# Attention's row maxima: turned by two-byte transfers through memory instead of TensorE transposes and a ScalarE copy

## The chip, the cores and the metric

The kernel runs on one core of a Trainium2 chip: TensorE (matrix products and transposes), VectorE, ScalarE, GpSimd, SyncE, which issues most of the transfers, and 16 DMA engines that carry them out. The metric is the device time of one execution in microseconds (us).

## The reference

A tokenizing layer, attention over 8 batches of S = 3264 tokens (3136 from the image, 128 of text), and a feed-forward part with a selection of tokens. The change touches attention alone: 8 heads of size 8, 4 key heads (each is used by two query heads), a causal mask and a softmax.

```python
k = jnp.repeat(k, GROUPS, axis=1)
scores = jnp.einsum('bhqd,bhkd->bhqk', q, k) / jnp.sqrt(jnp.float32(HD)).astype(q.dtype)
causal = jnp.triu(jnp.full((s, s), -jnp.inf, dtype=scores.dtype), k=1)
scores = scores + causal
attn = jax.nn.softmax(scores.astype(jnp.float32), axis=-1).astype(q.dtype)
out = jnp.einsum('bhqk,bhkd->bhqd', attn, v)
```

## The kernel before

The softmax subtracts each query's exact maximum. To do so the kernel computes every score twice.

The work is cut into 112 units (`UNITS`): 8 batches, 7 tiles of queries (`Q_TILES`, tile 0 with 256 queries, tiles 1 to 5 with 512, tile 6 with 448), 2 groups of 4 heads. A unit is passed in steps, one for each block of 128 keys that its queries may see; there are 1568 steps (`STEPS`). A unit of tile 6 has 25 or 26 of them, one of tile 0 has 2.

In a step TensorE makes the scores of the 4 heads as keys x queries (line 1120, two pairs of heads, each score tile in one of three PSUM banks, `S_RING`). ScalarE takes the exponential of each (line 1080) and frees its bank. On diagonal blocks GpSimd clears the masked corner (line 1039). Then TensorE multiplies with the values (line 1144).

The maximum enters as two more rows of the queries: `q_rows` holds 48 rows of queries for each head and, in rows 48 and 49, the maximum as a bf16 high part and a bf16 rest. The matching rows of `k_rows` hold -1, so that the score product itself subtracts the maximum.

Those maxima come from a first pass over the same products, with queries on the partitions: line 861 (and line 868, the mask on the diagonal) writes `max_scores`, VectorE reduces it (line 913). These products of a unit are spread between the steps of earlier units (`slots_at`), so that the last stands `place[AHEAD]` score columns, less the unit's own length, before the unit's first step. With AHEAD = 6 that is a long lead for a unit of a small tile and some 8 or 9 steps for one of tile 6. When a unit's last maximum is there, VectorE joins the parts (line 879) and GpSimd splits the result into high part and rest (lines 1022 and 1024, `max_split`, with queries on the partitions).

Now the maxima must lie along a row, for each head one partition. TURN_STEPS = 2 steps after the step of the last product, TensorE turns up to four blocks of `max_split` (line 844) into the next of the three score banks, ScalarE copies the bank to `max_rows` (line 1062, for tile 6 also line 1064) between the two pairs of exponentials of that step, and SyncE sends it with two transfers (four for tile 6, lines 949 and 952) into `q_rows`. TensorE waits for these (`rows_set`) before a unit's first score. Units 0 to 5 are turned in a loop ahead of this one, by VectorE; the rest, 106 units, in the main loop.

The order on each engine is written out by hand. SyncE handles one list, `transfers`, sorted by score columns passed: maxima of a unit, or a finished unit's reload of queries for the next batch and store of its outputs (`store`, four buffers).

Of the kernel before, what the change touches and what calls it, by code (L numbers as in the profile page):

```python
# [13 lines left out]
BF16 = mybir.dt.bfloat16  # L14
# [3 lines left out]
P = 128  # L18
# [641 lines left out]

def attention(nc, q_terms, k_terms, v_blocks, masks, heads_out):

    with ExitStack() as ctx:
# [46 lines left out]
        with nc.Block(no_gpsimd_drain=True) as block:  # L710
# [28 lines left out]
        high_ready = sem("max_high_parts_ready")  # L739
        bank_read = sem("score_banks_read")  # L740
        s_ready = sem("scores_ready")
        p_masked = sem("probs_masked")
# [4 lines left out]
        step_sems = [*keys_loaded, *unit_loaded, max_ready, max_used, chain, split_ready, rows_copied, *rows_set,  # L747
                     row_max_ready, high_ready, bank_read, s_ready, p_masked, p_used, o_ready, o_copied, *o_stored]

# [51 lines left out]
        order = [op for ops in slots_at for op in ops]  # L801
        TURN_STEPS = 2
        last_max_step = {u: max(k for k, ops in enumerate(slots_at) if MAX_OPS[u][-1] in ops) for u in range(AHEAD, NU)}
        turn_step = {u: last_max_step[u] + TURN_STEPS for u in range(AHEAD, NU)}
        turned_at = [[u for u in range(AHEAD, NU) if turn_step[u] == k] for k in range(len(STEPS))]
        turned_last = [u for u in range(AHEAD, NU) if turn_step[u] >= len(STEPS)]


        score_bank, turned_bank = {}, {}
        banks = 0  # L810
        for k in range(len(STEPS)):
            for s in range(GH):
                if s == GKV:
                    for u in turned_at[k]:
                        turned_bank[u] = banks
                        banks += 1
                score_bank[k, s] = banks
                banks += 1
        for u in turned_last:
            turned_bank[u] = banks  # L820
            banks += 1
# [114 lines left out]
        def rows_by(u, base):  # L936

            return 16 * MAX_PARTS * sum(2 if unit(n)[1] == QT - 1 else 1 for n in range(base, u + 1) if n % 2 == u % 2)

        def maximum_rows(sp, u, base):  # L940
            g, t = unit(u)
            if base == 0:
                sp.wait_ge(rows_copied, copies_by(u, base))
            else:
                sp.wait_ge(bank_read, turned_bank[u] + 1)
            whole = width[t] // P * P
            for part in range(MAX_PARTS):
                to = q_rows[HEAD_ROWS + part:P:HALF, g, :, begin[t]:begin[t] + width[t]]
                sp.dma_start(to[:, :, 0:whole],
                             max_rows[part * GH:(part + 1) * GH, u % 2, 0:whole]).then_inc(rows_set[u % 2], 16)  # L950
                if whole < width[t]:
                    sp.dma_start(to[:, :, whole:],
                                 max_rows[part * GKV:(part + 1) * GKV, u % 2, whole:whole + P]).then_inc(rows_set[u % 2], 16)

        with nc.Block(no_gpsimd_drain=True) as block:
# [21 lines left out]
        with nc.Block(no_gpsimd_drain=True) as block:  # L977
            @block.sync
            def _(sp):
# [8 lines left out]
                def reload(u):  # L988
                    g, t = UNITS[u]
                    sp.wait_ge(s_ready, score_bank[first_step[u + 1] - 1, GH - 1] + 1)  # L990
                    load_queries(sp, u // BU + 1, g, t, unit_loaded[u % BU])
# [23 lines left out]
            def _(pool):  # L1015
                def split_maxima(u):
                    blocks = -(-width[unit(u)[1]] // P)
                    high = max_split[:, u % 2, 0:blocks, 0, :]
                    pool.wait_ge(row_max_ready, u - AHEAD + 1)
                    if u >= AHEAD + 2:  # L1020
                        pool.wait_ge(s_ready, turned_bank[u - 2] + 1)
                    nc.gpsimd.tensor_copy(high, row_max[:, u % 2, 0:blocks]).then_inc(high_ready, 1)  # L1022
                    pool.wait_ge(high_ready, u - AHEAD + 1)
                    nc.gpsimd.tensor_tensor(max_split[:, u % 2, 0:blocks, 1, :], row_max[:, u % 2, 0:blocks], high,
                                            ALU.subtract).then_inc(split_ready, 1)

                for k in range(len(STEPS)):
                    for u in range(AHEAD, NU):
                        if last_max_step[u] == k - 1:
                            split_maxima(u)  # L1030
                    if k not in DIAGONAL:
                        continue
                    u, j = STEPS[k]
                    o = j * P - begin[UNITS[u][1]]
                    keys = min(P, S - j * P)
                    for p in range(2):
                        pool.wait_ge(bank_read, score_bank[k, GKV * (p + 1) - 1] + 1)
# [8 lines left out]
            def _(act):  # L1046
# [6 lines left out]

                def copy_turned(u):
                    t = unit(u)[1]
                    n = turned_bank[u]
                    act.wait_ge(s_ready, n + 1)
                    if u >= AHEAD + 2:
                        act.wait_ge(rows_set[u % 2], rows_by(u - 2, AHEAD))
                    turned = scores[0:MAX_PARTS * GH, n % S_RING].bitcast(BF16)  # L1060
                    w = width[t] // P * P
                    last = nc.scalar.copy(max_rows[:, u % 2, 0:w], turned[:, 0:w])
                    if w < width[t]:
                        last = nc.scalar.copy(max_rows[0:MAX_PARTS * GKV, u % 2, w:w + P],
                                              turned[0:MAX_PARTS * GKV, w:w + P])
                    last.then_inc(bank_read, 1)

                for k, (u, j) in enumerate(STEPS):
# [5 lines left out]
                    for s in range(GH):  # L1074
                        if s == GKV:
                            for m in turned_at[k]:
                                copy_turned(m)
                        n = score_bank[k, s]
                        act.wait_ge(s_ready, n + 1)
# [3 lines left out]
                    if u >= 1 and k == first_step[u]:  # L1083
                        copy_out(u - 1)
                for m in turned_last:
                    copy_turned(m)
                copy_out(NU - 1)

            @block.tensor
            def _(pe):  # L1090
# [9 lines left out]

                def turn_rows(u):
                    n = turned_bank[u]
                    pe.wait_ge(split_ready, u - AHEAD + 1)
                    if n >= S_RING:
                        pe.wait_ge(bank_read, n - S_RING + 1)
                    turn(u, scores[0:MAX_PARTS * GH, n % S_RING].bitcast(BF16)).then_inc(s_ready, 1)

                def score_pair(k, p):
# [6 lines left out]
                    for v in range(GKV):  # L1115
                        n = score_bank[k, GKV * p + v]
                        if n >= S_RING:
# [10 lines left out]
                def outputs(k, part):  # L1128
# [4 lines left out]
                    if part == 0:  # L1133
                        pe.wait_ge(bank_read, score_bank[k, GH - 1] + 1)
                        if k in DIAGONAL:
# [19 lines left out]
                for k in range(len(STEPS)):  # L1155
# [5 lines left out]
                    if k >= 2 and not ends(k - 2):  # L1161
                        outputs(k - 2, 1)
                    for u in turned_at[k]:
                        turn_rows(u)
                    for op in ops[cut:]:
# [8 lines left out]
                outputs(len(STEPS) - 1, 0)  # L1174
                for u in turned_last:
                    turn_rows(u)
                outputs(len(STEPS) - 1, 1)
# [522 lines left out]
def program(nc, a, out):  # L1700

    def scratch(name, shape, dt=F32):
# [5 lines left out]
    v_blocks = scratch("v_blocks_dram", (B, GROUPS, P, KB * GKV * VW))  # L1708
    heads = scratch("heads_dram", (B, NH, HD + 1, S))
    inverse = scratch("inverse_dram", (B, NH, S))  # L1710
    weights = scratch("weights_dram", (B, S))
# [4 lines left out]
           (a["centre"], a["mean"], a["cos"], a["sin"], a["identity"]), h0, q_terms, k_terms, v_blocks)  # L1716
    attention(nc, q_terms, k_terms, v_blocks, a["masks"], heads)
    inverse_sums(nc, heads, inverse)
# [108 lines left out]
```

## Time and profile before

| | us |
|---|---|
| median of 3 runs | 4730.88 (4729.51 to 4734.19) |
| the profiled execution | 4728.16 |
| its span | 4726.4 |
| the attention's main loop in it, from 884 to 4363 | 3479 |

The profiled execution is 1.8 us longer than its span (what lies around the first and the last instruction) and lies 2.7 us below the median. PE is TensorE's products, PEld its loading of weights, DVE is VectorE, ACT ScalarE, POOL GpSimd, SPq the instructions of SyncE that issue transfers. A row of the timeline begins with its start and its duration; neighbouring instructions of one kind are merged into one row with their count, and pipelined products of a row overlap those of the next.

### The profile page before, as it was taken

How to read it: one execution, taken by the hardware profiler on the slowest of the kernel's cores; microseconds unless marked ns; L12 is line 12 of the kernel's file. 1: busy time of each engine (PE TensorE's matmuls, PEld its weight loads, DVE VectorE, ACT ScalarE, POOL GpSimd, SP SyncE). 2: the span in 40 equal slices, each digit the busy share in tenths (PEclk: the TensorE clock that was granted, in tenths of full speed). 3: DMA queues.
4: the chain of work that ended last, by engine and by line, in shares of the span. 5: the costliest groups of instructions: out<-in, count | busy, mean ns of one | idle time of the engine just before them, and what ended most of it. 6: DMA issues, size and time to landing. Idle time of an engine off the chain costs nothing. (4 is left out here: it accounts for less than half of the span.)

```text
span 4726.4 us, 104823 instructions
## 1 busy us (share of the span) xinstructions
PE 4304.1 (91%) x42578; PEld 1507.7 (32%) x42578; DVE 3802.8 (80%) x4206; ACT 3592.9 (76%) x7294; POOL 637.0 (13%) x1298
## 2 busy tenths in 40 slices
PE   7888884799999999999999999999999999999793
PEld 2333331233333333333333333333333333333222
DVE  3445545899989988998999899899989998993675
ACT  3444441489888988988898889888888988898581
POOL 1222221100010011001100100010011001000220
PEclk9999996699999999999999999999999999999895
DMA  4333323100010010001000100010010000000424
GB/s 136 93 101 102 91 65 110 35 10 9 6 41 9 9 25 22 9 6 38 11 9 6 41 9 7 8 41 9 6 38 11 9 6 7 4 3 4 110 79 117
DMA packets 136949, 171.29 MB, mean 36 GB/s; under 512 B 27164, under 2 KB 111780, under 8 KB 135700
## 3 DMA queue, kind: packets, MB, share of 16 engines
q1 hardware_dynamic: 133732, 159.83, 12.4%
q8 instruction: 338, 5.54, 0.5%
q10 hardware_dynamic: 2736, 4.76, 0.3%
q14 instruction: 143, 1.17, 0.1%
HBM read 98.02 MB, written 65.65 MB: 35 GB/s over the span
## 5 line engine op out<-in xcount | busy, mean ns | idle before, releaser
L913 DVE TENSOR_REDUCE part_max<-max_scores 128x2 f32<-128x1024 f32 (+3 forms) x3024 | 3165.8, 1106 | 308.6 <-PE max_scores L861 198.4
L1080 ACT ACTIVATE probs<-scores 128x512 f32<-128x512 f32 (+4 forms) x6272 | 2992.4, 537 | 405.3 <-PE scores L1120 308.3
L1144 PE MATMUL out_acc<-probs,v_keys 128*32 128x256 f32 (+2 forms) x23424 | 1782.1, 376 | 0.5 <-POOL probs L1039 0.4
L1120 PE MATMUL scores<-q_rows,k_rows 50*128 50x512 bf16 (+4 forms) x6272 | 1240.9, 352 | 33.6 <-ACT probs L1080 30.8
L861 PE MATMUL max_scores<-k_rows,q_rows 48*128 48x512 bf16 (+3 forms) x6272 | 1122.6, 369 | 158.5 <-DVE part_max L913 87.2
L861 PEld LDWEIGHTS max_scores<-k_rows,q_rows 48*128 48x128 bf16 x6272 | 297.7, 93 | 1223.5 <-DVE part_max L913 606.6
L1144 PEld LDWEIGHTS out_acc<-probs,v_keys 128*32 128x32 f32 x23424 | 461.5, 108 | 707.9 <-issue 608.8
L1120 PEld LDWEIGHTS scores<-q_rows,k_rows 50*128 50x128 bf16 x6272 | 482.1, 94 | 426.1 <-ACT probs L1080 250.9
L1039 POOL TENSOR_SCALAR_AFFINE_SELECT probs<-probs 128x256 f32<-128x256 f32 (+1 forms) x832 | 334.9, 404 | 1668.0 <-ACT probs L1080 1661.7
L571 ACT ACTIVATE gate<-gate_ps,b_sb 128x448 f32<-128x448 f32 x252 | 148.3, 631 | 287.1 <-PE gate_ps L484 266.1
L1022 POOL CAST max_split<-row_max 128x16 bf16<-128x16 f32 (+1 forms) x106 | 20.8, 197 | 1548.1 <-DVE row_max L879 1527.1
L868 PE MATMUL max_scores<-masks_sb 64*128 64x128 bf16 (+1 forms) x3264 | 208.8, 207 | 0.0
L625 DVE TENSOR_TENSOR gated<-gate,x_taps 128x448 f32<-128x448 f32 x168 | 106.3, 675 | 91.2 <-ACT gate L571 88.8
L868 PEld LDWEIGHTS max_scores<-masks_sb 64*128 64x128 bf16 (+1 forms) x3264 | 154.8, 98 | 40.2 <-issue 4.2
L625 DVE TENSOR_TENSOR gated<-gate,x_both 128x448 f32<-128x448 f32 x84 | 53.3, 656 | 129.5 <-ACT gate L571 129.4
L512 PE MATMUL token_ps<-gated,w3b_sb 128*128 128x448 f32 x168 | 88.7, 610 | 60.6 <-DVE gated L625 57.6
L1482 DVE RECIPROCAL rstd<-std 128x512 f32<-128x512 f32 (+1 forms) x28 | 85.9, 3067 | 37.1 <-ACT std L1400 37.1
L396 POOL TENSOR_TENSOR full<-rot 128x448 f32<-128x448 f32 (+1 forms) x64 | 68.7, 1075 | 330.7 <-DVEq L365 330.7
L1080 ACT ACT_TABLE_LOAD x1 | 1.3, 1283 | 123.7 <-PEq L754 123.7
L1408 ACT ACTIVATE hidden<-hidden_ps,ff_b_sb 128x512 f32<-128x512 f32 (+1 forms) x112 | 66.7, 646 | 36.3 <-PE hidden_ps L1351 36.0
L348 DVE RECIPROCAL rstd<-std 128x448 f32<-128x448 f32 (+1 forms) x32 | 86.3, 2697 | 7.5 <-ACT std L334 6.9
L1696 ACT COPY turned<-turned_ps 128x512 f32<-128x512 f32 (+1 forms) x28 | 16.2, 586 | 98.7 <-PE turned_ps L1685 77.6
(128 smaller groups left out, 2265.5 us busy)
## 6 DMA issues: line engine op xcount, KB each, us to landing
q_terms_dram<-q_st SPq DMA_DIRECT2D x168, 112.0 KB
q_rows<-q_terms_dram SPq DMA_DIRECT2D x160, 96.0 KB, 2.2
v_keys<-v_blocks_dram SPq DMA_DIRECT2D x16, 832.0 KB, 9.3
v_blocks_dram<-v_st SPq DMA_DIRECT2D x24, 512.0 KB, 3.7
x_taps<-in_x SPq DMA_DIRECT2D x96, 116.0 KB, 2.9
k_rows<-k_terms_dram SPq DMA_DIRECT2D x32, 306.0 KB, 6.5
k_terms_dram<-k_st SPq DMA_DIRECT2D x168, 56.0 KB
h_dram<-h SPq DMA_DIRECT2D x28, 224.0 KB, 1.9
```

The source lines that it names most:

```text
L348: nc.vector.reciprocal(rstd[:, 0:w], std[:, 0:w]).then_inc(rstd_ready, 1)
L512: last = nc.tensor.matmul(token_ps[:, 0:CT], w3b_sb[:, u - KS], gated[:, g % GATE_RING], start=False, stop=(u == UNITS_T - 1), skip_group_ ...
L571: nc.scalar.activation(gate[:, g % GATE_RING], gate_ps[:, g % 2, 0:CT], ACT.Sigmoid, bias=b2_sb[:, u:u + 1]).then_inc(sigmoid_ready, 1)
L625: nc.vector.tensor_tensor(gated[:, g % GATE_RING].rearrange("p (h w) -> p h w", h=IMG_ROWS), gate[:, g % GATE_RING].rearrange("p (h w) -> ...
L861: last = nc.tensor.matmul(max_scores[to:to + m, n % M_RING, v, 0:keys], q_rows[rows, g, p, q0:q0 + m], k_rows[rows, u // BU % KEY_RING, g, ...
L868: last = nc.tensor.matmul(max_scores[to:to + m, n % M_RING, v, keys - m + HALF * half:keys], masks_sb[rows, 1 + 2 * half, 0:m], masks_sb[r ...
L913: nc.vector.tensor_reduce(part_max[0:m, u % 2, i, :, p, c], max_scores[0:m, n % M_RING, :, 0:keys], AX_X, ALU.max).then_inc(max_used, 1)
L1039: nc.gpsimd.affine_select(block_probs, block_probs, [[0, GKV], [1, keys]], ALU.is_ge, 0.0, base=0, channel_multiplier=-1).then_inc(p_maske ...
L1080: nc.scalar.activation(probs[0:keys, k % P_RING, s, o:width[t]], scores[0:keys, n % S_RING, o:width[t]], ACT.Exp, scale=float(HD) ** -0.5) ...
L1120: nc.tensor.matmul(scores[0:keys, n % S_RING, o:width[t]], k_rows[rows, u // BU % KEY_RING, g, j * P:j * P + keys], q_rows[rows, g, p, beg ...
L1144: last = nc.tensor.matmul(out_acc[VW * s:VW * s + VW, lo:hi], v_keys[0:keys, u // BU % KEY_RING, g, j, v * VW:(v + 1) * VW], probs[0:keys, ...
L1482: nc.vector.reciprocal(rstd[:, m % 2, 0:w], std[:, m % 2, 0:w]).then_inc(rstd_ready, 1)
```

## The change

For units 6 to 111 the turn by TensorE and the copy by ScalarE go. Instead SyncE waits for the split (`split_ready`) and stores `max_split` as it is to a new tensor in memory, `max_split_dram` (two slots, for even and odd units), waits until this store has landed (`split_stored`), and reads it back column by column: for each of the two parts and the four heads of the group one load of as many elements as the tile has queries, each element two bytes, 16 bytes behind the last one, into one partition of `q_rows`. For tile 6 the last 64 queries of each head are a load of their own. GpSimd's split of a unit now waits for the store of the unit two before it rather than for that unit's turn. A unit's place in SyncE's list is one step earlier than before. The score banks are used by scores alone. Units 0 to 5 stay as they were.

```diff
-        transfers = [(began[min(turn_step[u] + 1, len(STEPS))], 0, u) for u in range(AHEAD, NU)]
+        transfers = [(began[last_max_step[u] + 2], 0, u) for u in range(AHEAD, NU)]
...
+        def turned_rows(sp, u, g, t, whole):
+
+            blocks = -(-width[t] // P)
+            sp.wait_ge(split_ready, u - AHEAD + 1)
+            if u >= AHEAD + 2:
+                sp.wait_ge(rows_set[u % 2], rows_by(u - 2, AHEAD))
+            sp.dma_start(split_out[u % 2, 0:blocks].rearrange("i p x -> p i x"),
+                         max_split[:, u % 2, 0:blocks].rearrange("p i a h -> p i (a h)")).then_inc(split_stored[u % 2], 16)
+            sp.wait_ge(split_stored[u % 2], splits_by(u))
+            for part in range(MAX_PARTS):
+                rows = split_out[u % 2].rearrange("i p x -> (i p) x")[:, part * GH:(part + 1) * GH]
+                for v, r in [(v, r) for v in range(GKV) for r in range(GKV)]:
+                    at = HEAD_ROWS + part + HALF * v
+                    to = q_rows[at:at + 1, g, r, begin[t]:begin[t] + width[t]]
+                    sp.dma_start(to[:, 0:whole], rows[0:whole, GKV * v + r][None],
+                                 allow_slow_non_contiguous=True).then_inc(rows_set[u % 2], 16)
+                    if whole < width[t]:
+                        sp.dma_start(to[:, whole:], rows[whole + HALF * r:whole + HALF * (r + 1), GKV * v][None],
+                                     allow_slow_non_contiguous=True).then_inc(rows_set[u % 2], 16)
...
                     if u >= AHEAD + 2:
-                        pool.wait_ge(s_ready, turned_bank[u - 2] + 1)
+                        pool.wait_ge(split_stored[u % 2], splits_by(u - 2))
...
-                        if s == GKV:
-                            for m in turned_at[k]:
-                                copy_turned(m)
...
-                    for u in turned_at[k]:
-                        turn_rows(u)
...
+    split = scratch("max_split_dram", (2, QB, P, MAX_PARTS * GH), BF16)
```

On TensorE, at the turn of unit 23 (in unit 22's steps), the order before is this: products of maxima (line 861), scores (1120) and outputs (1144) alternate, and the turn (844) stands between two half steps.

```order
L861 MATMUL max_scores<-k_rows,q_rows 128x512 x2
L1120 MATMUL scores<-q_rows,k_rows 128x512 x2
L1144 MATMUL out_acc<-probs,v_keys 32x256 x4
L861 MATMUL max_scores<-k_rows,q_rows 128x512 x2
L1120 MATMUL scores<-q_rows,k_rows 128x512 x2
L1144 MATMUL out_acc<-probs,v_keys 32x256 x4
L844 MATMUL scores<-masks_sb,max_split 8x128 x4
L861 MATMUL max_scores<-k_rows,q_rows 128x512 x2
L1120 MATMUL scores<-q_rows,k_rows 128x512 x2
L1144 MATMUL out_acc<-probs,v_keys 32x256 x4
```

And in the changed kernel at the same place:

```order
L842 MATMUL max_scores<-k_rows,q_rows 128x512 x2
L1098 MATMUL scores<-q_rows,k_rows 128x512 x2
L1122 MATMUL out_acc<-probs,v_keys 32x256 x4
L842 MATMUL max_scores<-k_rows,q_rows 128x512 x2
L1098 MATMUL scores<-q_rows,k_rows 128x512 x2
L1122 MATMUL out_acc<-probs,v_keys 32x256 x4
```

The four transposes are gone, and the half steps follow each other without them; line numbers have moved (842 for 861, 1098 for 1120, 1122 for 1144).

On ScalarE, in unit 22's steps, the copy for unit 23 stood behind 26 of the 56 exponentials of full width:

```order
L1080 ACTIVATE probs<-scores 128x512 x4
L1052 COPY out_sb<-out_acc 128x512
L1080 ACTIVATE probs<-scores 128x512 x26
L1062 COPY max_rows<-scores 8x512
L1080 ACTIVATE probs<-scores 128x512 x30
L1080 ACTIVATE probs<-scores 128x384 x4
```

In the changed kernel they are one run:

```order
L1067 ACTIVATE probs<-scores 128x512 x4
L1056 COPY out_sb<-out_acc 128x512
L1067 ACTIVATE probs<-scores 128x512 x56
L1067 ACTIVATE probs<-scores 128x384 x4
```

Only the copy is gone; the copy of a unit's outputs (line 1052, now 1056) stays.

On SyncE, the maxima of unit 11 (tile 5) and unit 12 (tile 6), with unit 10's reload and store between them, were these transfers:

```order
L949 DMA q_rows<-max_rows 2x2x512 x2
L701 DMA q_rows<-q_terms_dram 48x2x512 x2
L985 DMA heads_dram<-out_sb 9x512 x4
L949 DMA q_rows<-max_rows 2x2x384
L952 DMA q_rows<-max_rows 2x2x64
L949 DMA q_rows<-max_rows 2x2x384
L952 DMA q_rows<-max_rows 2x2x64
```

In the changed kernel (the first rows for unit 12; the pair of 384 and 64 elements comes eight times):

```order
L945 DMA max_split_dram<-max_split 128x4x8
L953 DMA q_rows<-max_split_dram 1x512x1 x8
L701 DMA q_rows<-q_terms_dram 48x2x512 x2
L989 DMA heads_dram<-out_sb 9x512 x4
L945 DMA max_split_dram<-max_split 128x4x8
L953 DMA q_rows<-max_split_dram 1x384x1
L956 DMA q_rows<-max_split_dram 1x64x1
```

The place among the other transfers is the same here; two transfers have become a store and eight loads, four have become a store and sixteen.

## Rows read from the trace of the kernel before

**Rows 1.** Busy time by stretch: the main loop, some full steps, one early load.

```profile
core 0: us, PE busy (x) PEld busy (x) DVE busy (x) ACT busy (x) POOL busy (x), PEclk, DMA share, GB/s
884.00:4363.00 3479.00, 3357.43 (x39311) 1161.64 (x39311) 3125.42 (x3150) 3070.64 (x6505) 377.88 (x1044) 0.99 0.06 15
1476.00:1492.00 16.00, 15.78 (x176) 5.27 (x174) 15.32 (x17) 15.02 (x29) 0.42 (x2) 1.00 0.01 2
770.00:773.00 3.00, 0.00 (x0) 0.00 (x0) 0.23 (x1) 0.00 (x0) 0.00 (x0) 0.50 0.37 109
```

**Rows 2.** ScalarE's groups: busy, mean ns, idle before and its releasers.

```profile
L1080 ACT ACTIVATE probs<-scores 128x512 f32<-128x512 f32 (+4 forms) x6272 | 2992.4, 537 | 405.3 <-PE scores L1120 308.3 <-issue 0.3
...
L1062 ACT COPY max_rows<-scores 8x512 bf16<-8x512 bf16 (+2 forms) x106 | 54.8, 517 | 2.5 <-PE scores L1120 2.5
```

**Rows 3.** Timeline of TensorE around the turn of unit 23 (start, duration).

```profile
1478.90 0.64 PE L1144 MATMUL out_acc<-probs,v_keys 128*32 128x256 f32 x8
1479.47 0.39 PE L861 MATMUL max_scores<-k_rows,q_rows 48*128 48x512 bf16 x2
...
1480.01 0.64 PE L1144 MATMUL out_acc<-probs,v_keys 128*32 128x256 f32 x8
1480.46 0.39 PE L844 MATMUL scores<-masks_sb,max_split 128*8 128x128 bf16 x4
1480.78 0.39 PE L861 MATMUL max_scores<-k_rows,q_rows 48*128 48x512 bf16 x2
1481.01 0.69 PE L1120 MATMUL scores<-q_rows,k_rows 50*128 50x512 bf16 x2
1481.63 0.64 PE L1144 MATMUL out_acc<-probs,v_keys 128*32 128x256 f32 x8
...
1482.73 0.64 PE L1144 MATMUL out_acc<-probs,v_keys 128*32 128x256 f32 x8
```

**Rows 4.** Timeline: ends of splits, and first scores, of units 12, 13, 23, 24.

```profile
1194.65 0.22 POOL L1024 TENSOR_TENSOR max_split<-row_max,max_split 128x16 bf16<-128x16 f32 x1
...
1210.30 0.67 PE L1120 MATMUL scores<-q_rows,k_rows 50*128 50x448 bf16 x2
...
1249.19 0.22 POOL L1024 TENSOR_TENSOR max_split<-row_max,max_split 128x16 bf16<-128x16 f32 x1
...
1268.53 0.35 PE L1120 MATMUL scores<-q_rows,k_rows 50*128 50x448 bf16 x2
...
1476.82 0.22 POOL L1024 TENSOR_TENSOR max_split<-row_max,max_split 128x16 bf16<-128x16 f32 x1
...
1503.64 0.70 PE L1120 MATMUL scores<-q_rows,k_rows 50*128 50x512 bf16 x2
...
1527.22 0.22 POOL L1024 TENSOR_TENSOR max_split<-row_max,max_split 128x16 bf16<-128x16 f32 x1
...
1544.34 0.66 PE L1120 MATMUL scores<-q_rows,k_rows 50*128 50x512 bf16 x2
```

**Rows 5.** SyncE's issuing instructions by tensor: shortest, median, longest ns.

```profile
L949 SPq DMA_DIRECT2D q_rows<-max_rows x224: 495/501/562, 806.1 to 4304.3; - x112
...
L1297 SPq DMA_DIRECT2D wr_sb<-in_wr x1: 432/432/432, 4390.0 to 4390.0; - x1
...
L721 SPq DMA_DIRECT2D masks_f<-in_masks x1: 377/377/377, 770.0 to 770.0; - x1
```

**Rows 6.** Transfers: one queue's packets, MB, share; then KB, us to landing.

```profile
q1 hardware_dynamic: 133732, 159.83, 12.4%
...
out<-turned SPq DMA_DIRECT2D x48, 128.0 KB, 1.9
...
masks_f<-in_masks SPq DMA_DIRECT2D x1, 320.0 KB, 3.0
...
digit_steps_sb<-in_digit_steps SPq DMA_DIRECT2D x1, 24.0 KB, 1.9
```

**Rows 7.** SyncE's waits: us in total, times, longest.

```profile
SPq L949 <- ACT probs L1080: 1338.9, 94, 39.0
SPq L701 <- PE scores L1120: 1071.3, 90, 26.9
```

More of the change, by code:

```diff
@@ L658, in _, with attention @@
                     sum_and_rest(pool, m)
-def attention(nc, q_terms, k_terms, v_blocks, masks, heads_out):
+def attention(nc, q_terms, k_terms, v_blocks, masks, split_out, heads_out):
     with ExitStack() as ctx:
@@ L740, in attention @@
         bank_read = sem("score_banks_read")
+        split_stored = [sem("max_split_stored_even"), sem("max_split_stored_odd")]
         s_ready = sem("scores_ready")
@@ L936, in rows_by @@
         def rows_by(u, base):
-            return 16 * MAX_PARTS * sum(2 if unit(n)[1] == QT - 1 else 1 for n in range(base, u + 1) if n % 2 == u % 2)
+            return 16 * MAX_PARTS * (GH if base else 1) * sum(2 if unit(n)[1] == QT - 1 else 1 for n in range(base, u + 1) if n % 2 == u % 2)
         def maximum_rows(sp, u, base):
             g, t = unit(u)
[L942 to L945, printed above, removed]
             whole = width[t] // P * P
+            if base != 0:
+                turned_rows(sp, u, g, t, whole)
+                return
+            sp.wait_ge(rows_copied, copies_by(u, base))
             for part in range(MAX_PARTS):
@@ L953, in maximum_rows, with splits_by @@
                                  max_rows[part * GKV:(part + 1) * GKV, u % 2, whole:whole + P]).then_inc(rows_set[u % 2], 16)
+        def splits_by(u):
+            return 16 * len(range(u % 2 + AHEAD, u + 1, 2))
+        def turned_rows(sp, u, g, t, whole):
[16 more added lines that the diff above has]
+                                     allow_slow_non_contiguous=True).then_inc(rows_set[u % 2], 16)
         with nc.Block(no_gpsimd_drain=True) as block:
@@ L989, in reload @@
                     g, t = UNITS[u]
-                    sp.wait_ge(s_ready, score_bank[first_step[u + 1] - 1, GH - 1] + 1)
+                    sp.wait_ge(s_ready, GH * first_step[u + 1])
                     load_queries(sp, u // BU + 1, g, t, unit_loaded[u % BU])
@@ L1036, in _ @@
                     for p in range(2):
[L1037 removed]
+                        pool.wait_ge(bank_read, GH * k + GKV * (p + 1))
                         block_probs = probs[0:keys, k % P_RING, GKV * p:GKV * (p + 1), o:o + keys]
@@ L1052, in copy_out @@
                     nc.scalar.copy(out_sb[:, u % O_RING, 0:w], out_acc[:, 0:w]).then_inc(o_copied, 1)
[L1054 to L1066, printed above, removed]
                 for k, (u, j) in enumerate(STEPS):
@@ L1084, in _ @@
                         copy_out(u - 1)
-                for m in turned_last:
-                    copy_turned(m)
                 copy_out(NU - 1)
@@ L1099, in run_slot @@
                     slots[0] += 1
[L1101 to L1106, printed above, removed]
                 def score_pair(k, p):
@@ L1115, in score_pair @@
                     for v in range(GKV):
-                        n = score_bank[k, GKV * p + v]
+                        n = GH * k + GKV * p + v
                         if n >= S_RING:
@@ L1133, in outputs @@
                     if part == 0:
-                        pe.wait_ge(bank_read, score_bank[k, GH - 1] + 1)
+                        pe.wait_ge(bank_read, GH * (k + 1))
                         if k in DIAGONAL:
@@ L1162, in _ @@
                         outputs(k - 2, 1)
-                    for u in turned_at[k]:
-                        turn_rows(u)
                     for op in ops[cut:]:
@@ L1174, in _ @@
                 outputs(len(STEPS) - 1, 0)
-                for u in turned_last:
-                    turn_rows(u)
                 outputs(len(STEPS) - 1, 1)
@@ L1716, in program @@
            (a["centre"], a["mean"], a["cos"], a["sin"], a["identity"]), h0, q_terms, k_terms, v_blocks)
-    attention(nc, q_terms, k_terms, v_blocks, a["masks"], heads)
+    attention(nc, q_terms, k_terms, v_blocks, a["masks"], split, heads)
     inverse_sums(nc, heads, inverse)
```

20 lines of the change are left out of this document (2 added, 18 removed).

## The prediction

> **What bounds the kernel now.** I began with a table of busy time by stretch, to see which engine has no room [rows 1]. The attention loop is 3479 of the span's 4726.4 us. In it TensorE is busy 3357 us (96.5%), VectorE 3125 (90%) and ScalarE 3071 (88%). In a stretch of full 512-column steps, 1476 to 1492 us, it is 15.8, 15.3 and 15.0 of 16 us. So three engines run nearly abreast and TensorE, which serves both others in one program order, is the one without idle time. The granted clock is 0.99 to 1.00 there, the upper of its two levels. The transfers are the opposite: the DMA engines are 6% busy in the loop.
>
> Next I read the groups of ScalarE's instructions, with what they cost and what it waited for [rows 2]. Its exponentials wait 308 us for scores, in short pieces, so a microsecond taken out of TensorE's order is a candidate for a microsecond of the end, as long as the other engines can follow. The copies that the change removes are busy 55 us. That is a group's sum, not a delay.
>
> What one turn delays is read from TensorE's order around it [rows 3]. The groups of output products start at 1478.90, 1480.01, then (behind the four transposes at 1480.46) at 1481.63, and 1482.73. So a half step takes 1.11 or 1.10 us, and the one with the turn 1.62: 0.51 us more. From an output group to the next product of maxima are 0.57 us without the turn (1478.90 to 1479.47) and 0.77 with it (1480.01 to 1480.78): 0.20 us are TensorE's own. The other 0.31 lie between the score group at 1481.01, recorded with 0.69 us, and the outputs at 1481.63. There the second score waits for a bank, and ScalarE frees it late because its copy stands between two exponentials.
>
> **What goes.** Every unit from 6 on, 106 of them, loses its turn. Upper bound: 0.51 us each, 54 us, and a little more for the 16 units of the last tile, whose turn has two copies: 57. Lower bound: the 0.20 us that TensorE itself spends, 21 us, if VectorE cannot follow. VectorE is idle 0.68 us in the 16 us stretch around this turn [rows 1], hardly more than the 0.51 that would go, so I do not take the whole. I take 0.40 per turn, nearer to the upper end since TensorE and ScalarE both gain: 106 x 0.40 = 42 us.
>
> **What comes.** The split maxima go to memory in one store, SyncE waits until it has landed, and then issues 8 loads of up to 512 pieces of two bytes (16 loads for a unit of the last tile, where each head's last 64 queries go apart). In place of 244 transfers in the loop (212 and 32) there are 106 stores and 90 x 8 + 16 x 16 = 976 loads.
>
> How long they may take: from the end of the split on GpSimd to TensorE's first score of that unit [rows 4]. Unit 24 (tile 5): 1527.44 to 1544.34, 16.9 us. Unit 12 (tile 6, even): 1194.87 to 1210.30, 15.4. Unit 13 (tile 6, odd): 1249.41 to 1268.53, 19.1. Unit 23 (tile 4) has 1477.04 to 1503.64, 26.6, and smaller tiles have more. Less the half microsecond that one turn fewer in between takes away (a whole one for unit 13, with two more turns behind it): 16.4, 14.9 and 18.1.
>
> What a load costs is in no row, since no transfer here moves two bytes. The nearest rows [rows 5]: SyncE is held 0.50 us for each of today's transfers of the maxima, 0.43 for a load of 128 pieces of 8 bytes, and 0.38 for one of 640 pieces of 512 bytes. So the number of pieces does not set it, and I take 0.5. By the landings [rows 6] that load of 640 pieces is in memory 3.0 us after its issue, against 1.9 for a load of 128 pieces. In the 3 us from 770 the DMA engines are 37% busy [rows 1], 16 x 3.0 x 0.37 / 640 = 28 ns a piece. If a piece of two bytes takes no longer, 512 of them over 16 engines are 32 x 28 ns = 0.9 us. Far bounds: 0.43 us for 128 pieces scaled by four, 1.7 us; or the mean of the whole queue, 12.4% of 16 x 4726 us over 133,732 packets, 70 ns a packet [rows 6], which makes 2.2 us. I take 0.5 as SyncE's pace, with the engines' part beneath it.
>
> The store I take at 2.0 us from issue to landing, as the output's 1.9 (3.0 is the bound, from the 640 pieces), the last load at another 2.0 [rows 6]. A unit of 8 loads then needs 2.0 + 8 x 0.5 + 2.0 = 8.0 us against 16.4, a unit of the last tile 2.0 + 16 x 0.5 + 2.0 = 12.0 against 14.9 or 18.1. Nothing is late, and the term is zero. With 0.9 for the long loads the last tile's even units need 15.2 and are late by 0.3, 8 times.
>
> The Trainium skill speaks against this change: by "DMA: Bandwidth & Descriptors", in its rules for kernel authors, a strided last dimension becomes one descriptor per element and should be rearranged, and a plain transfer used as a transpose is 19 times slower than the transposing one. With 261 GB/s for the latter, which that page's section on latency states, 8 KB would take 0.6 us, my estimate, and the sum would stay as it is.
>
> SyncE as a queue: 1082 issues of 0.5 us and 106 waits of 1.9 are 740 us, less 122 for the 244 that go. It has 1339 and 1071 us of waiting for ScalarE and TensorE in front of its transfers of maxima and its query loads alone [rows 7], so it has room. Behind a held SyncE stand the stores of the outputs and the query loads of the next batch; the former have four buffers, the latter are wanted eight or more units later. In two places per batch a turn's group is moved ahead of unit 12's or 13's output stores; those wait some 6 us more and nobody waits for them in that time. GpSimd's split now waits for the store of the unit two before, which has landed by then. The transfers for units 0 to 5 are as they were.
>
> Sum: the profiled execution took 4728.2 us (span 4726.4 and 1.8 around it); less 42 it is 4686. The median of the runs is 2.7 us above that execution, so I name 4730.9 - 42 = 4689 us, 0.9% less. With 0.20 and with the full turn, 4710 and 4674.
>
> **Rivals.** *The rows come late (slower).* If pieces of two bytes hold SyncE or the engines in proportion to their number, TensorE stands at the first score of the large units, and behind it everything. With d us for a long load: tile 6 is late by 8d - 6.9 (8 even units) and 8d - 10.1 (8 odd ones), tile 5 by 8d - 12.4 (16 units). At d = 1.4 that is 8 x 4.3 + 8 x 1.1 = 43 us, the whole gain; this is the point from which it decides. At 1.7, 8 x 6.7 + 8 x 3.5 + 16 x 1.2 = 101 us, 4790; at 2.2, 8 x 10.7 + 8 x 7.5 + 16 x 5.2 = 229, 4918. For it: no row shows so small a piece, and all the pieces of a load go to one partition. Against it: the 640-piece row. Chance 0.27.
>
> By "Perfetto Trace Analysis", in its section on the DMA instruction issued by hardware descriptor generation, the recorded window ends only when all descriptors have been generated, which would make those 0.38 us for 640 pieces the generation itself; the rule gives d of 0.5 or less.
>
> *VectorE takes the bound over (no change).* The turn's time was also when VectorE caught up. At less than 0.09 us recovered per turn the gain is under 9.5 us: 4721 to 4740. For it: only 0.68 us of idle in 16. Against: it is idle 354 us in the loop, and its reductions are fed by the very TensorE order that shortens. Chance 0.11.
>
> **Chances.** A change of 0.2% (9.5 us) is about what can be told from none here. The forecast, 4674 to 4710, has 0.62. Late rows have 0.27, spread from 4741 up, half of it above 4800; no change 0.11. Nearly all of the forecast is faster: 0.62; the same 0.11, slower 0.27. Left out by 4670 to 4800 are some 0.02 below and 0.14 above.
>
> **What would show it.** Right: no transpose and no copy of maxima in the loop; half steps of 1.11 us throughout; SyncE held about 0.5 us per load whether it has 64, 384 or 512 pieces; the last load of a unit of tile 6 some 12 us behind its split; no wait of TensorE for transfers of q_rows. Wrong: SyncE held a microsecond or more for a long load, loads that land ever later behind their issue, TensorE's scores released by a transfer at the first step of units of tiles 5 and 6; or, with rows in time, VectorE without idle and TensorE waiting for it where the turn was.

## The result, and the profile after

The changed kernel takes 6311.57 us (median of 4 runs, 6292.73 to 6315.15), the kernel before beside it 4731.99 (4 runs): a ratio of 1.333, 95% interval 1.331 to 1.335. It is slower by a third. I had named 4689 and a range that ended at 4800.

First the stretches of the changed kernel, with the columns of [rows 1]: the whole main loop, a stretch in which TensorE waits for the rows of unit 12, the stretch right behind it, and one in which it waits for something else.

```profile
884.00:5943.00 5059.00, 3649.97 (x38920) 1158.89 (x38920) 3144.91 (x3150) 3043.12 (x6384) 377.98 (x1043) 0.81 0.69 11
1318.00:1334.20 16.20, 0.00 (x0) 0.00 (x0) 1.37 (x2) 0.24 (x2) 0.45 (x2) 0.61 1.08 12
1334.30:1351.40 17.10, 16.60 (x108) 3.22 (x108) 9.68 (x8) 9.91 (x21) 0.00 (x0) 0.50 0.02 5
1460.20:1473.10 12.90, 0.00 (x0) 0.00 (x0) 0.00 (x0) 0.53 (x2) 0.00 (x0) 0.56 0.82 19
```

The loop takes 5059 us instead of 3479. The DMA engines are 69% busy in it (6% before) and move only 11 GB/s: busy with little data. (The share adds up the times of the packets; packets that overlap on an engine are each counted, so it can pass 1.) In the second and the fourth stretch no product runs at all. In the third, TensorE runs again, but the granted clock is 0.50, the lower of its two levels (1.2 GHz).

What ended TensorE's waits in the changed kernel (us in total, times, longest):

```profile
PE scores L1098 <- DMA q_rows<-max_split_dram: 527.2, 36, 19.0
PE out_acc L1122 <- issue: 309.9, 30, 17.0
PE scores L1098 <- ACT probs L1067: 197.7, 65, 30.8
PE max_scores L842 <- issue: 158.5, 16, 16.4
PE scores L1098 <- issue: 101.6, 10, 14.7
PE max_scores L849 <- issue: 35.8, 5, 14.5
```

The first row is the rival that I had named: rows that come late. The rows with "issue" I had not named. There TensorE waits for nothing that the profile shows; I read them as a next instruction that has not come, which the profile does not name. The same view of the kernel before has no such row for TensorE's products. This is how it looks in the timeline of the changed kernel, in the middle of a group of eight output products:

```profile
1459.59 0.58 PE L1122 MATMUL out_acc<-probs,v_keys 128*32 128x224 f32 x7
1473.16 0.58 PE L1122 MATMUL out_acc<-probs,v_keys 128*32 128x224 f32 x1 [12.99 <-issue]
```

Seven products run, and the eighth comes 12.99 us later. Instructions come by transfers too: some queues of the profile are of the kind "instruction". Two rows of the queues of the changed kernel (packets, MB, share of 16 engines):

```profile
q1 hardware_dynamic: 597580, 160.71, 60.4%
q8 instruction: 334, 5.47, 1.0%
```

The first queue had 133,732 packets and 12.4% before [rows 6]. The queue of instructions moves the same 5.5 MB as before in twice the share (0.5% before) of a longer span, some 2.7 times the time. Its packets in the trace bear the reading out: 94 of 334 took over 3 us, the longest 14.2, and before none of 338 took over 1.5. One of 16 KB ends at 1471.90, 1.3 us before the eighth product.

The sum of the loss: 527 us for late rows, 606 in the four rows with "issue", 167 more than before behind ScalarE's exponentials (197.7 against 30.8; ScalarE's own copies of the outputs wait 182.2 us there for their stores, which four buffers no longer cover), and 293 by which TensorE's products are busy longer, with the granted clock at 0.81 instead of 0.99 (busy 3649.97 in the loop against 3357.43 in [rows 1], with 391 products fewer in the record). Together 1593; the spans differ by 1582.6 us (6309.0 against 4726.4). The 10 us between are about what TensorE waits less for VectorE (76.0 us against 87.2).

### The profile page after: what moved, and what is told of

Its sections match the earlier page's. It is cut to its first block and busy times, and to the rows that moved or that the text cites. A ratio compares the mean times of both kernels' runs of the same rounds, so it can differ in the third digit from the quotient of the medians.

```text
span 6309.0 us, 104645 instructions
## 1 busy us (share of the span) xinstructions
PE 4595.1 (73%) x42182; PEld 1503.3 (24%) x42182; DVE 3821.5 (61%) x4206; ACT 3563.9 (56%) x7172; POOL 637.1 (10%) x1298
## 3 DMA queue, kind: packets, MB, share of 16 engines
q1 hardware_dynamic: 597580, 160.71, 60.4%
## 5 line engine op out<-in xcount | busy, mean ns | idle before, releaser
L1122 PE MATMUL out_acc<-probs,v_keys 128*32 128x256 f32 (+2 forms) x23424 | 1948.4, 404 | 310.4 <-issue 309.9
L1098 PE MATMUL scores<-q_rows,k_rows 50*128 50x512 bf16 (+4 forms) x6272 | 1314.3, 384 | 827.5 <-DMA q_rows<-max_split_dram 527.2
L842 PE MATMUL max_scores<-k_rows,q_rows 48*128 48x512 bf16 (+3 forms) x6272 | 1210.3, 397 | 306.2 <-issue 158.5
L1122 PEld LDWEIGHTS out_acc<-probs,v_keys 128*32 128x32 f32 x23424 | 482.9, 112 | 1149.3 <-issue 962.5
L849 PE MATMUL max_scores<-masks_sb 64*128 64x128 bf16 (+1 forms) x3264 | 222.4, 216 | 35.8 <-issue 35.8
L1056 ACT COPY out_sb<-out_acc 128x512 f32<-128x512 f32 (+2 forms) x112 | 61.9, 553 | 198.3 <-DMA heads_dram<-out_sb 182.2
L484 PE MATMUL gate_ps<-h,w2p_sb 64*128 64x448 f32 x336 | 89.3, 609 | 2.3 <-ACT h L563 2.2
L462 PE MATMUL hidden_ps<-x_taps,w1p_sb 128*64 128x448 f32 x336 | 78.0, 573 | 14.3 <-DMA x_taps<-in_x 14.3
```

Of the source, the lines that this page charges most:

```text
L484: nc.tensor.matmul(gate_ps[:, g % 2, 0:CT], w2p_sb[C * e:C * (e + 1), u], h1[C * e:C * (e + 1), n % 2], start=True, stop=True).then_inc(ga ...
L842: last = nc.tensor.matmul(max_scores[to:to + m, n % M_RING, v, 0:keys], q_rows[rows, g, p, q0:q0 + m], k_rows[rows, u // BU % KEY_RING, g, ...
L849: last = nc.tensor.matmul(max_scores[to:to + m, n % M_RING, v, keys - m + HALF * half:keys], masks_sb[rows, 1 + 2 * half, 0:m], masks_sb[r ...
L1098: nc.tensor.matmul(scores[0:keys, n % S_RING, o:width[t]], k_rows[rows, u // BU % KEY_RING, g, j * P:j * P + keys], q_rows[rows, g, p, beg ...
L1122: last = nc.tensor.matmul(out_acc[VW * s:VW * s + VW, lo:hi], v_keys[0:keys, u // BU % KEY_RING, g, j, v * VW:(v + 1) * VW], probs[0:keys, ...
```

## Experiments

Rounds of the kernel before beside them gave medians of 4729.55 to 4736.58 us. The contiguous loads, the shorter copy and the rows turned by the transfer were measured four or five times, the others once each.

**What a two-byte piece costs.** The kernel before with ten groups of transfers behind its end. A group's time runs from its first issue to the first issue of the next group, since SyncE waits in between until all has landed.

```diff
+group(0, [(one[at[0][0]:at[0][0] + 1, 0, 0:TILE], rows[:, 0][None])])
+group(1, [(one[p:p + 1, r, 0:TILE], rows[:, x][None]) for x, (p, r) in enumerate(at)])
+group(2, [(one[16 * x:16 * x + 1, 0, 0:TILE], rows[:, x][None]) for x in range(8)])
+group(3, [(wide[:, x, :, 0], rows[:, x].rearrange("(p i) -> p i", i=QB)) for x in range(8)])
...
+group(6, [(one[p:p + 1, r, TILE:2 * TILE], row_sb[0:1].rearrange("p (n x) -> p n x", x=8)[:, :, x]) for x, (p, r) in enumerate(at)])
```

> The kernel before, with a test of its own behind the last output: ten groups of transfers issued by SyncE one after the other, each group waited for, nothing else running. Group 0 is one load as in the change (512 pieces of 2 bytes, 16 bytes apart in memory, into one partition); group 1 is eight of them into the same four partitions as in the change; group 2 eight into eight partitions 16 apart; group 3 eight that spread their 512 pieces over 128 partitions; groups 4 and 5 are group 1 with pieces of 4 and 12 bytes; group 6 is group 1 read from one partition instead of memory; group 7 goes from memory to memory; group 8 from 128 partitions to memory; group 9 is group 1 with the pieces contiguous in memory. Theory: the pieces pile up where they are written, one partition takes them one after the other, some 6 ns each. Then group 0 takes some 4 us, group 1 some 24 us (4096 pieces), groups 4 to 6 about the same as group 1, and groups 2, 3, 7, 8 and 9 only what SyncE needs to issue eight loads plus a landing, some 7 us. Rival A, the reads from a few KB of memory are what is slow: groups 2, 3, 7 as slow as group 1, groups 6, 8 and 9 fast. Rival B, a piece costs an engine some 100 ns wherever it goes: all groups but 9 take 25 us or more.

Timeline of SyncE in this kernel; each row is one group's issues (start, duration, number):

```profile
4733.24 0.60 SPq L1210 DMA_DIRECT2D pieces_one<-in_identity  x1
4739.44 5.21 SPq L1210 DMA_DIRECT2D pieces_one<-in_identity  x8
4771.09 5.19 SPq L1210 DMA_DIRECT2D pieces_one<-in_identity  x8
4796.73 5.33 SPq L1210 DMA_DIRECT2D pieces_wide<-in_identity  x8
4803.73 5.24 SPq L1210 DMA_DIRECT2D pieces_big<-in_identity  x8
4821.98 7.40 SPq L1210 DMA_DIRECT2D pieces_big<-in_identity  x8
4839.48 11.58 SPq L1210 DMA_DIRECT2D pieces_one<-pieces_row  x8
4872.27 7.65 SPq L1210 DMA_DIRECT2D pieces_dram<-in_identity  x8
4906.35 4.25 SPq L1210 DMA_DIRECT2D pieces_dram<-pieces_from  x8
4945.48 2.32 SPq L1210 DMA_DIRECT2D pieces_one<-in_identity  x8
```

Eight loads as in the change, each into one partition and all into four, take 31.65 us (4739.44 to 4771.09), 7.7 ns for each of 4096 pieces. SyncE has issued them after 5.2 us. The same reads, with four pieces into each of 128 partitions, take 7.00 us (4796.73 to 4803.73). So it is not the reading and not the number, but where the pieces go. Read from SBUF, into the same four partitions, it is 32.8 us (4839.48 to 4872.27). The engines' share, in the same stretches (columns as in [rows 1]), for one load, eight loads, and eight loads spread:

```profile
4733.24:4739.44 6.20, 0.00 (x0) 0.00 (x0) 0.00 (x0) 0.00 (x0) 0.00 (x0) 0.50 0.04 0
4739.44:4771.09 31.65, 0.00 (x0) 0.00 (x0) 0.00 (x0) 0.00 (x0) 0.00 (x0) 0.50 1.14 0
4796.73:4803.73 7.00, 0.00 (x0) 0.00 (x0) 0.00 (x0) 0.00 (x0) 0.00 (x0) 0.50 0.30 1
```

Sixteen engines times the share and the time, divided by the number of pieces, is 8 ns of an engine for a piece of the lone load and of the spread ones, and 141 ns for a piece of the eight loads. The lone load took its 6.20 us with the engines 4% busy. So its time does not lie in the engines' recorded work, and with more loads behind it the engines are held as well.

Misses: the theory gave some 6 ns a piece and 24 us. Eight destinations that lie 16 partitions apart take 25.6 (4771.09 to 4796.73) instead of 7, although each partition gets half as many pieces; pieces of 4 and of 12 bytes take 18.3 and 17.5 us (they lie 16 bytes apart in the partition too, so size and spacing are not told apart); and memory, which has no partitions, is no cheaper a target for two-byte pieces (34.1 and 39.1 us instead of 7). So the spreading over 128 partitions is shown to help; why so many pieces into one place are slow stays open. Contiguous rows, the last group, are in within 5 us (the span ends at 4950.3).

**The changed kernel with contiguous loads** (same store, wait and number of loads; the split is read as it lies in memory, unturned):

```diff
+straight = part in (0, 1)
...
-sp.dma_start(to[:, 0:whole], rows[0:whole, GKV * v + r][None],
+sp.dma_start(to[:, 0:whole], (flat[a0:a0 + whole] if straight else rows[0:whole, GKV * v + r])[None],
```

> The changed kernel with the same store, the same wait and the same number of loads of the same size, but each load takes its elements contiguously from memory (it leaves out the turn: the maxima reach the wrong queries). Theory, the two-byte pieces are the whole loss: the rows come in time, the turn's time is gained as forecast, 4680 to 4710 us, no TensorE wait for q_rows and none for instructions, granted clock back at 0.96. Rival, the way through memory with its wait and its 976 loads in SyncE's queue is the loss: 6000 us or more.

4709.6 us, ratio 0.9955 (0.9939 to 0.9972). TensorE no longer waits for rows or instructions. SyncE is held 252 ns a load (median) instead of 626. So the pieces are the whole loss, and the gain that is left is 20 us, not 42. Where the other half went is read below.

**Only the rests in two-byte pieces**, the high parts contiguous (the same edit, with one line otherwise):

```diff
+straight = part in (0,)
```

> The changed kernel with the loads of the high parts contiguous and those of the rests in two-byte pieces, so half the pieces and the same number of loads (it leaves out the turn of the high parts). Theory, the pieces pile up one after the other: a unit's 2048 pieces take some 12 us instead of 24, which fits behind most units and is late by a few us for tile 6 alone, 4700 to 5000 us, much less than half of the loss. Rival, the loss goes with the number of pieces: half of it, some 5500 us.

5096.26 us, above the 5000 of the theory and far below the rival's 5500. Half of the pieces cost 387 us over the contiguous loads, a quarter of what all cost (1602). The loss is not proportional. By the 7.7 ns, half of a unit's pieces take some 15 us, half of the 31 us that the loop before gave a unit. TensorE still waits 139.0 us for rows and 55 for instructions.

**The rows two units earlier** (`AHEAD` 8 in place of 6):

```diff
-AHEAD = 6
+AHEAD = 8
```

> The changed kernel with AHEAD = 8 instead of 6, so that a unit's maxima are complete one tile earlier and have some 20 to 30 us more to travel. Theory, rows that come late at the first step of the large units are the larger part of the loss: these waits (527 us in the changed kernel) go and the clock comes back with them, below 5400 us. Rival, TensorE mostly stands because its instructions and the stores of the outputs are stuck behind the pieces in the DMA engines (some 600 us of waits for nothing visible): that stays, 5600 us or more.

5915.0 us. The longest waits of TensorE are now:

```profile
PE out_acc L1122 <- issue: 526.7, 67, 16.8
PE max_scores L849 <- issue: 108.4, 10, 16.7
PE scores L1098 <- ACT probs L1067: 107.6, 99, 23.6
```

No row of TensorE's waits for the maxima is left, and the time falls by 397 us of the 1582. (Two units more are turned ahead of the loop, so 104 units instead of 106 have pieces.) That is the rival's side: 5600 us or more. The waits for instructions grow to 772 (with 73.6 and 63.4 of further rows). Late rows were a part only.

**Pieces that nobody needs.** The kernel before, turns and all, with 8 loads of two-byte pieces more per unit into one partition each of an unused tile:

```diff
+sp.dma_start(aside[at:at + 1, u % 2, r, 0:width[t]], pieces[:, part * GH + GKV * v + r][None],
+             allow_slow_non_contiguous=True).then_inc(aside_set[u % 2], 16)
```

> The kernel before, with its turns on TensorE and its transfers of the maxima as they are, and behind each unit's transfers 8 loads more, of as many two-byte pieces as the unit has queries each, from the query terms in memory into one partition apiece of a tile that no engine reads. Nobody waits for their contents. My theory (pieces that queue at one partition hold the DMA engines, and with them output stores, rows of other units and TensorE's instructions): nearly as slow as the changed kernel, 5500 to 6300 us, TensorE waiting 400 us or more for instructions, granted clock below 0.90. Rival (TensorE loses its time because the rows it needs come late, 527 us of waits and the clock that falls behind them; pieces that nobody needs are nearly free): 4735 to 4950 us.

6015.7 us. TensorE's waits in this kernel:

```profile
PE out_acc L1162 <- issue: 516.0, 62, 16.3
PE scores L1138 <- ACT max_rows L1080: 115.2, 8, 18.3
PE max_scores L863 <- issue: 114.8, 15, 12.1
PE scores L1138 <- issue: 102.5, 14, 13.6
PE max_scores L870 <- issue: 96.9, 10, 14.2
```

830 us in rows with "issue", from transfers on which nothing depends but a few of the kernel's own rows behind them (which is how I read the 115.2). This shows that the pieces hold up what shares the DMA engines with them. The rival, at most 4950, falls.

**The same pieces, spread.** The changed kernel, with each load's pieces sent to 128 partitions of a tile of their own; the subtraction of the maxima is left out:

```diff
-sp.dma_start(to[:, 0:whole], rows[0:whole, GKV * v + r][None],
+sp.dma_start(spread[:, u % 2, part, GKV * v + r, 0:n],
+             rows[0:whole, GKV * v + r:GKV * v + r + 1].rearrange("(p j) x -> p j x", j=n),
```

> The changed kernel with the same store, the same wait, the same number of loads and the same two-byte pieces read from the same places in memory; only the destination differs: each load's pieces go to 128 partitions of a tile of their own (up to 4 or 5 per partition), so the rows of maxima in q_rows stay at zero (the subtraction of the maxima is left out; q_rows is cleared once ahead of the first loads, which may cost some 5 to 15 us at the start). My theory (pieces for one partition queue up at that partition, and what queues there holds up the DMA engines for rows, stores and TensorE's instructions): the pieces are harmless when spread, 4700 to 4760 us, no wait of TensorE for instructions of more than some 50 us in sum, granted clock 0.94 or above, although the queue carries as many packets as in the changed kernel. Rival (the number of the two-byte pieces, or their reads from memory, is what fills the queue): 5500 us or more.

4738.3 us, of which 13 are the clearing at the start (TensorE's wait there is 53.7 us against 40.8). Its queue:

```profile
q1 hardware_dynamic: 597580, 160.71, 17.4%
```

To the packet as many as in the changed kernel, with 17.4% of the engines' time instead of 60.4%. No row of TensorE's waits with "issue" is left, and the mean granted clock is 0.98 in the loop. The destination decides.

**A shorter copy for the turn.** The kernel before, its turned blocks 32 partitions apart, so that ScalarE's copy is of 128 partitions by 128 elements:

```diff
-turn(u, scores[0:MAX_PARTS * GH, n % S_RING].bitcast(BF16)).then_inc(s_ready, 1)
+turn_wide(u, scores[:, n % S_RING].bitcast(BF16)).then_inc(s_ready, 1)
```

> The kernel before, with the turn kept on TensorE but the transposed maxima of each block of 128 queries put 32 partitions further on, so that ScalarE's copy is one of up to 128 partitions by 128 elements in place of one of 16 by 512, and two transfers per block carry them into q_rows (up to 8 or 10 per unit in place of 2 or 4). If ScalarE's copy is what a turn costs beyond TensorE's own 0.20 us, and half of it is given back behind the turn as with the straight loads: copies of about 0.25 to 0.3 us in place of 0.53, 4700 to 4722 us, ratio 0.993 to 0.998. Rival (the copy is hidden, or what it frees is all given back to VectorE): 4727 to 4735.

4787.61 us, ratio 1.0111 (1.0093 to 1.0129): slower, and my theory of the copy falls. The copy takes 0.27 us in place of 0.52 [rows 2], but the half step stays as it was. The last row stands elsewhere, behind a turn in tile 6:

```profile
1492.67 0.64 PE L1160 MATMUL out_acc<-probs,v_keys 128*32 128x256 f32 x8
1493.13 0.24 PE L854 MATMUL scores<-masks_sb,max_split 128*32 128x128 bf16 x4
...
1494.29 0.64 PE L1160 MATMUL out_acc<-probs,v_keys 128*32 128x256 f32 x8
...
1264.88 0.99 PE L1136 MATMUL scores<-q_rows,k_rows 50*128 50x448 bf16 x2 [1.55 <-ACT max_wide L1081]
```

1492.67 to 1494.29 is 1.62 us, as in [rows 3]. The last row is the price: up to ten transfers per unit let the copy wait for the slot of the unit two before, and behind that wait TensorE's scores take 0.99 us instead of some 0.4 (granted clock 0.63 in the 9 us from there, 1.00 in the 4 before). By the steps' lengths 28 us are lost in tile 6, and 27 in tiles 0 and 1 (below).

Why the half step with a turn is 1.62 us long, if not for the copy, is seen in the same trace: what ends just before the second score, and what does not.

```profile
1493.33 0.59 ACT L1096 ACTIVATE probs<-scores 128x512 f32<-128x512 f32 x1
...
1493.81 0.27 ACT L1081 COPY max_wide<-scores 128x128 bf16<-128x128 bf16 x1
...
1493.98 0.39 PE L1136 MATMUL scores<-q_rows,k_rows 50*128 50x512 bf16 x1
```

The exponential ends at 1493.92 and the score starts at 1493.98, while the copy runs on to 1494.08. In the kernel before it is the same: the exponential ends at 1481.25, the second score starts at 1481.31, and the copy ends at 1481.70. So the score waits for an exponential and not for the copy. This fits the bank that the turn takes, one of three: the score behind it needs the bank of one exponential later. A fourth bank was not tried.

**The rows turned by the transfer.** The store is of 128-column blocks padded with zeros, and one transposing load brings the rows back into a tile, from which the two (four) transfers of the kernel before go on:

```diff
+sp.dma_start(max_wide[:, u % 2, 0:blocks * P], split_out[u % 2, 0:blocks].rearrange("i p x -> (i p) x"),
+             transpose=True).then_inc(turned_in[u % 2], 16)
+sp.wait_ge(turned_in[u % 2], splits_by(u))
```

> The changed kernel with the rows turned by the transfer itself: max_split is padded with zeros to 128 columns per block, stored to memory in pieces of 256 bytes (up to 128 KB per unit), read back by one transposing load of up to 512 by 128 elements into a tile of 128 partitions, and carried into q_rows by the two transfers (four for tile 6) that the kernel before has. No piece of two bytes is left, and one wait of SyncE more. My theory (the idea of the change is sound, its two-byte pieces into one partition are what costs): as with the straight loads, 4700 to 4722 us, ratio 0.993 to 0.998, no wait of TensorE for transfers. Rival (a transposing load writes its elements one by one as well, and holds the DMA engines as the pieces do, or the longer chain of three landings comes late for tile 6, which leaves 14.9 us): above 4760 us, with TensorE waiting for max_wide's rows.

4711.23 us (5 runs, 4705.81 to 4716.19), ratio 0.9955 (0.9942 to 0.9969): faster than both kernels. It leaves nothing of the computation out. Timeline of SyncE for unit 12 in this kernel:

```profile
1193.20 0.40 SPq L949 DMA_DIRECT2D max_split_dram<-max_padded  x1
1195.20 1.15 SPq L952 DMA_TRANSPOSE max_wide<-max_split_dram  x1
1197.63 0.54 SPq L957 DMA_DIRECT2D q_rows<-max_wide  x1
```

2.4 us for the transposing load up to the next issue, which waits for its landing: 16 times the bytes and yet a thirteenth of the 31.65 us. The rule that I had set against the change, from the Trainium skill, "DMA: Bandwidth & Descriptors", in its rules for kernel authors (rearrange a strided last dimension; use the transposing transfer, 19 times faster), agrees with this trace in kind. Here the factor is 13, for one transposing load in place of eight loads of pieces.

## Why the prediction was wrong, step by step

**The step that failed: "512 of them over 16 engines are 32 x 28 ns = 0.9 us".** A load of 512 pieces into one partition takes 31.65 / 8 = 4.0 us when others stand behind it, above the far bound of 2.2. In engines' time a piece of the lone load took 8 ns, less than the 28, and still the load landed only 6.20 us after its issue; in eight loads behind one another a piece held an engine for 141. So the price is not set by the engines' own work, from which I had reckoned it. The 640-piece row that I held against the rival [rows 5] writes to 128 partitions, the very case that the spread pieces show to be cheap: I took the number of pieces and their size from the row and left out where they go. I had even written that all pieces of a load go to one partition, and gave it no price.

**"I take 0.5 as SyncE's pace" was near, and misled.** SyncE is held 0.63 us for a median load. Unit 12 of the changed kernel, in the timelines of SyncE and TensorE:

```profile
1302.87 0.39 SPq L945 DMA_DIRECT2D max_split_dram<-max_split  x1
1305.83 0.50 SPq L953 DMA_DIRECT2D q_rows<-max_split_dram  x1
...
1310.92 4.29 SPq L953 DMA_DIRECT2D q_rows<-max_split_dram  x1
...
1319.14 0.62 SPq L956 DMA_DIRECT2D q_rows<-max_split_dram  x1
...
1334.27 0.56 PE L1098 MATMUL scores<-q_rows,k_rows 50*128 50x448 bf16 x2 [16.29 <-DMA q_rows<-max_split_dram]
```

Sixteen loads are issued in 13.9 us, where 8 were forecast; one of them is held 4.29 us. TensorE gets the rows 31.4 us after the store, not 12. The time of an issue says little about the time of the transfer: the lone load of the pieces' test was issued in 0.60 us and had landed after 6.20. So the short issue of the 640 pieces gave no d of 0.5 or less.

**"The store I take at 2.0 us from issue to landing" failed as well.** SyncE's wait for the stores (us in total, times, longest):

```profile
SPq L953 <- DMA max_split_dram<-max_split: 809.3, 106, 27.1
```

That is 7.6 us each on average, above the bound of 3.0. The median landing of the stores of four blocks, 92 of the 106, was 2.8 us; the long ones, up to 27.1, make the mean.

**The rival was right in kind, and its bounds were not.** "The rows come late" is the first row of the waits. At d = 4.0 its formula gives 201 + 175 + 314 = 690 us, and it prices only TensorE's wait for rows, measured at 527 of 1593 us.

**"Nothing is late, and the term is zero" failed, and no term stood for what shares the DMA engines.** I had looked at what waits for SyncE, not at what else the engines carry. A unit's pieces occupy them for some 29 us (on average 3,750 pieces by 7.7 ns), and the loop before gave a unit 31 (3479 / 112). Instructions, output stores, query loads (9.6 us to landing, 2.2 before) and the stores of the split maxima (GpSimd waits 146.1 us for them, besides SyncE) stand behind them. The unneeded pieces show that this alone can make most of the loss: 1279 us over the kernel before beside them.

**The granted clock was not expected to change.** Behind the stand at unit 12 it is at the lower level (0.50 in the 17 us that follow), and in the whole loop it falls from 0.99 to 0.81: 293 us of the sum.

**The gain of "106 x 0.40 = 42 us" was near per turn, by luck, and too large in the sum.** The 0.40 was a choice between 0.20 and 0.51, and the reason given for the 0.31 between them, the copy, was wrong (above). With contiguous loads the steps with a turn, each counted from its first score to the next step's, become 41 us shorter, 0.39 a turn. Of that, 20 us are given back in other steps, 17 of them where one batch ends and the next begins (tiles 0 and 1). The first three steps of unit 16, the first of tile 1 in the second batch, in the kernel before and then with contiguous loads (columns as in [rows 1]):

```profile
1330.50:1338.00 7.50, 6.82 (x86) 2.30 (x78) 7.14 (x7) 6.61 (x14) 0.59 (x2) 1.00 0.98 234
```

```profile
1324.30:1336.00 11.70, 11.52 (x87) 3.11 (x87) 8.25 (x8) 7.16 (x15) 0.82 (x2) 0.53 0.94 221
```

Nearly as many products, 7.5 us at a granted clock of 1.00 and 11.7 at 0.53. By the length of its steps that unit runs so in 6 of the 8 batches, and in 2 before; with the transposing load it is 6 of 8 too. With the shorter copy, which keeps the turns, it is 8 of 8, so the missing turns are not what it takes. Why the clock falls there more often stays open. VectorE, my rival for the bound, did not take it: TensorE waits 89.9 us for it with contiguous loads, 87.2 before.

**What held:** no turn and no copy in the loop, a median of about 0.6 us of SyncE per load whatever its length (single loads were held up to 12.7 us), and half steps of 1.11 to 1.13 us where TensorE did not stand (from 1300.42 to 1309.40, ahead of unit 12).

## What to carry to other kernels

Price a transfer by its destination as well: ask how many pieces of a load go to one place, not only how many there are. Before adding a transfer, ask what else the DMA engines carry in that time, instructions among it; waits marked "issue" on TensorE's products, which had none before, were the sign here. To turn a small tile outside TensorE, one transposing load of a padded tile did it here, for a gain of 20 us.

## What the runs showed of the hardware

- Eight loads of 512 two-byte pieces, each load into one partition: 31.65 us, 7.7 ns a piece; spread over 128 partitions, the 4096 pieces are in 1.7 us after the last issue.
- Pieces of 4 and 12 bytes, 16 bytes apart in the partition: 4.5 and 4.3 ns each.
- A piece took 8 ns of an engine's time in a lone load, and 141 ns in eight loads that followed one another into four partitions.
- TensorE stood up to 17.0 us in "issue" beside such transfers, instruction packets took up to 14.2 us (1.5 before), and the granted clock of the whole loop fell from 0.99 to 0.81.
- An issue by SyncE of 512 two-byte pieces takes 0.63 us, of one contiguous row 0.25, of a transposing load of 128 KB 1.15.
